# An mLSTM layer and a routed expert layer on one core: GpSimd's selects tied to VectorE's steps, with the statistics, totals, gates and filler matmuls rearranged

### What is the reference?

```python
# mixer, for each head; q from layernorm(x), k and v from the context
log_fg = log_sigmoid(fg); cs = [0, cumsum(log_fg)]
log_D = where(tril, cs[i+1] - cs[j+1], -inf) + ig.T
m = max(log_D, -1);  D = exp(log_D - m)
C = (q @ (k.T / sqrt(32))) * D
h = C / (max(|C.sum(-1)|, exp(-m)) + 1e-6) @ v
h = h * rsqrt(mean(h**2) + 1e-6)
x = x + h
# experts
xt = layernorm(x);  logits = xt @ w_router
top1 = argmax(softmax(logits));  gate = softmax(logits)[top1]
pos = running count of top1;  accepted = pos < 80
y = (silu(buf @ w_gate) * (buf @ w_up)) @ w_down
out = x + xt + where(accepted, y * gate, 0)
```

### Which lines change?

- GpSimd's select for chunk s + 3 waits, in even steps, for VectorE's scaled values of chunk s + 2, and in odd steps for the residual of that step.
- The column of ones beside the values becomes a column of KAPPA, and the floor of the totals is scaled once for each half (`scale_floor`); the totals then take two VectorE instructions, not three.
- Moments and statistics of pairs 0, 2 and 4 move to the odd steps 5, 9 and 13, ahead of the residual there. GpSimd's power on the row variances is taken once for four chunks, not for two.
- The gates are computed in matmuls of 128 tokens, not of 32.
- Two of ScalarE's value copies, the second half's logarithm and VectorE's `running_max(1)` come earlier; the diagonals of the last sequence come later.
- Filler matmuls (`warm`) stand at the start and between the last transposes; `counts(2)` stands ahead of `transpose_x1(NU - 2)`.

```diff
+    KAPPA = 1e-3 * float(HD) ** 0.5
...
-            nc.gpsimd.memset(ve[...][:, :, HD:H1], 1.0).then_inc(ones_set, 1)
+            nc.gpsimd.memset(ve[...][:, :, HD:H1], KAPPA).then_inc(ones_set, 1)
...
-            def row_scale(u):
-                pool.wait_ge(var_ready, u + 1)
-                v = rowsX[:, rows_of(u), D + 1]
-                nc.gpsimd.tensor_tensor(v, v, neghalf[:, 0:2], ALU.pow).then_inc(rstd_ready, 1)
+            def row_scale(q):
+                pool.wait_ge(var_ready, 2 * q + 2)
+                v = rowsX[:, q * CH:(q + 1) * CH, D + 1]
+                nc.gpsimd.tensor_tensor(v, v, neghalf[:, 0:CH], ALU.pow).then_inc(rstd_ready, 1)
             for s in range(NT):
                 if s % 2 == 0:
                     if s + 3 < NT:
+                        pool.wait_ge(vp_ready, n_state(s + 2))
                         mask_m(s + 3)
...
                 else:
-                    if s >= 5:
-                        row_scale((s - 5) // 2)
+                    if s in (7, 11, 15):
+                        row_scale((s - 7) // CH)
                     if s >= 9:
                         scatter_rows(s - 9)
                     if s + 3 < NT:
+                        if s >= 3:
+                            pool.wait_ge(norm_step, (s - 3) // 2 + 1)
                         mask_m(s + 3)
             scatter_rows(7)
             head_scale(NU - 1)
-            row_scale(NU - 2)
             scatter_rows(8)
             scatter_rows(9)
-            row_scale(NU - 1)
+            row_scale(B - 1)
...
             exp_args(0)
             copy_tok(0)
+            values(NT - 2)
+            values(NT - 1)
...
             decay_of(1, 0, NH)
-            values(NT - 2)
-            values(NT - 1)
+            softplus_ln(1)
             for s in range(NT):
...
-                if s == 0:
-                    softplus_ln(1)
...
-                if s in (5, 6):
-                    diagonals(s - 3)
+                if s in (5, 9):
+                    diagonals(2 + s // 9)
...
                 for i in range(2 * G):
-                    for t in range(HG):
-                        lo = n * P + t * HD
-                        last = nc.tensor.matmul(gate_bank[n // HN][t * HD:(t + 1) * HD, cols], qkT[:, i, lo:lo + HD],
-                                                wg[:, i, 0:2 * NH], start=(i == 0), stop=(i == 2 * G - 1))
+                    last = nc.tensor.matmul(gate_bank[n // HN][:, cols], qkT[:, i, chunk(n)], wg[:, i, 0:2 * NH],
+                                            start=(i == 0), stop=(i == 2 * G - 1))
...
+            def warm(k):
+                for _ in range(k):
+                    nc.tensor.matmul(pstate[:, 0:P], ident, ident, start=True, stop=True)
+
+            pe.wait_ge(warm_set, 1)
+            for _ in range(12):
+                nc.tensor.matmul(pstate[:, 0:P], dg[:, 0], dg[:, 0], start=True, stop=True)
             pe.wait_ge(cst_in, 16)
...
+            pe.wait_ge(state_ready, n_state(NT - 1))
+            counts(2)
+            warm(6)
             transpose_x1(NU - 2)
-            counts(2)
             router(NU - 2)
+            warm(7)
             transpose_x1(NU - 1)
             router(NU - 1)
+            warm(4)
             counts(3)
...
+            def scale_floor(f):
+                v = tok[:, f, :, 2 * R:3 * R]
+                V.tensor_scalar(v, v, KAPPA, KAPPA * NORM_EPS, ALU.mult, ALU.add).then_inc(floor_ready, 1)
...
                 link(V.scalar_tensor_tensor(out=n0, in0=t, scalar=-1.0, in1=t, op0=ALU.mult, op1=ALU.max))
-                link(V.tensor_tensor(n0, n0, f, ALU.max))
-                V.tensor_scalar(t, n0, NORM_EPS, 1e-3 * float(HD) ** 0.5, ALU.add, ALU.mult).then_inc(total_ready, 1)
+                V.scalar_tensor_tensor(out=t, in0=n0, scalar=KAPPA * NORM_EPS, in1=f, op0=ALU.add,
+                                       op1=ALU.max).then_inc(total_ready, 1)
...
                 if s == 1:
                     sum_log_forget(1)
+                    running_max(1)
                 if s == 2:
-                    running_max(1)
                     exp_arguments(1)
...
-                if s % 2 == 0 and s >= 4:
+                if s in (6, 10, 14):
                     moments((s - 4) // 2)
                 if s % 2 == 0 and s >= 2:
                     normalizer((s - 2) // 2)
-                if s % 2 == 0 and s >= 4:
+                if s in (6, 10, 14):
                     statistics((s - 4) // 2)
+                if s in (5, 9, 13):
+                    moments((s - 5) // 2)
+                    statistics((s - 5) // 2)
                 if s % 2 == 1 and 3 <= s < NT - 1:
                     residual((s - 3) // 2)
+                if s == 7:
+                    scale_floor(1)
```

More of the change, by code:

```diff
@@ L218, in build @@
         total_ready, wc_done, wc_ready = sem("total_ready"), sem("wc_done"), sem("wc_ready")
-        moments_ready = sem("moments_ready")
+        moments_ready, warm_set, floor_ready = sem("moments_ready"), sem("warm_set"), sem("floor_ready")
         gate_ready = sem("gate_ready")
@@ L363, in _ @@
             nc.gpsimd.memset(wr[:], 0.0).then_inc(zeros_set, 1)
-            nc.gpsimd.memset(ve[:].rearrange("p n (h d) -> p (n h) d", d=H1)[:, :, HD:H1], 1.0).then_inc(ones_set, 1)
+            nc.gpsimd.memset(ve[:].rearrange("p n (h d) -> p (n h) d", d=H1)[:, :, HD:H1], KAPPA).then_inc(ones_set, 1)
             pool.wait_ge(cst_in, 16)
@@ L389, in scatter_rows @@
                 pool.wait_ge(gate_ready, q + 1)
-                pool.wait_ge(rstd_ready, n // 2 + 1)
+                pool.wait_ge(rstd_ready, n // CH + 1)
                 if n == 0:
@@ L573, in exp_logits @@
                 a, z = GROUPS[q]
-                act.wait_ge(rstd_ready, z // 2)
+                act.wait_ge(rstd_ready, q + 1)
                 for n in range(a, z):
@@ L914, in _ @@
             V = nc.vector
+            V.memset(dg[:, 0], 0.0).then_inc(warm_set, 1)
             V.memset(wg[:], 0.0).then_inc(wg_ready, 1)
@@ L1081, in total @@
                 dve.wait_ge(hs_ready, 2 * u + 2)
+                dve.wait_ge(floor_ready, b // HB + 1)
                 n0 = small[:, 0]
@@ L1144, in norm_coefs @@
                 r = slice(f * HN, (f + 1) * HN)
-                dve.wait_ge(rstd_ready, (f + 1) * NU // 2)
+                dve.wait_ge(rstd_ready, (f + 1) * HB)
                 mean, rstd = (rowsX[:, r, D + i] for i in range(2))
@@ L1211, in _ @@
             scaled_values(1)
+            scale_floor(0)
             for s in range(NT):
```

### What does the profiler show before the change?

The page is one execution under the profiler, slowest core; times in us unless marked ns, Lnnn a source line. Parts: engine busy times, 40 slices in busy tenths (PEclk is TensorE's granted clock), DMA queues, the critical chain, the costliest instruction groups (busy, mean ns, idle before and its releaser), DMA issues.

```text
span 240.3 us, 9479 instructions
## 1 busy us (share of the span) xinstructions
PE 181.2 (75%) x3936; PEld 147.6 (61%) x3936; DVE 155.9 (65%) x427; ACT 105.8 (44%) x296; POOL 124.2 (52%) x126
## 2 busy tenths in 40 slices
PE   0898782855595685958773249899999999999980
PEld 0666662743374464747552149788888888888860
DVE  3775777857797799899795881255555556555540
ACT  2456776998576976595827340011111111111110
POOL 3131006310629443976879564336767576666752
PEclk9999687657599979797796556999999999999997
DMA  7999839256776977392017947758999999810100
GB/s 192 349 322 282 222 76 362 70 165 221 223 234 230 300 271 273 128 347 81 3 47 224 325 157 257 180 150 298 360 359 325 347 330 329 230 38 24 31 24 20
DMA packets 32426, 50.48 MB, mean 210 GB/s; under 512 B 5219, under 2 KB 17002, under 8 KB 32384
## 3 DMA queue, kind: packets, MB, share of 16 engines
q1 hardware_dynamic: 30080, 45.75, 60.8%
q0 software_dynamic: 2304, 4.12, 5.2%
HBM read 40.92 MB, written 9.58 MB: 210 GB/s over the span
## 4 chain that ended last, share of the span: by engine, by line
PE 48%; DVE 18%; issue 10%; ACT 7%; DMA 6%; SPq 6%; POOL 3%; POOLq 1%; ACTq 0%; DVEq 0%
PE pq L872 17%; PE pq L881 13%; DMA decay<-mrows 3%; DVE decay L1064 3%; PE pstate L890 3%; ACT decay L518 3%; POOL small L402 2%; DMA bias<-_L_xattn_fgate_bias_dram 2%; PE pown L751 2%; PE pearly L733 2%; SPq L261 2%; DVE hs L1120 2%; SPq L258 1%; PE pq L711 1%; PE pearly L856 1%
## 5 line engine op out<-in xcount | busy, mean ns | idle before, releaser
L630 ACT ACTIVATE qkT<-pq 128x160 f32<-128x160 f32 x32 | 9.7, 304 | 80.4 <-PE pq L872 76.1
L447 POOL DMA_INDIRECT out_dram<-qkT x32 | 29.2, 911 | 28.5 <-DVE qkT L1301 27.5
L518 ACT ACTIVATE decay<-decay,tok 128x128 f32<-128x128 f32 x128 | 39.7, 392 | 1.8 <-POOL decay L376 1.7
L402 POOL TENSOR_TENSOR small<-small,cst 128x16 f32<-128x16 f32 x8 | 23.8, 2978 | 31.2 <-DVE small L1094 31.2
L376 POOL TENSOR_SCALAR_AFFINE_SELECT decay<-decay 128x1024 f32<-128x1024 f32 x16 | 18.7, 1186 | 24.1 <-DMA decay<-mrows 23.7
L872 PE MATMUL pq<-qkT,W 128*64 128x80 f32 x704 | 29.3, 236 | 0.0
L440 POOL TENSOR_TENSOR qkT<-qkT 80x256 f32<-80x256 f32 x32 | 23.6, 738 | 6.9 <-DVE qkT L1278 6.3
L872 PEld LDWEIGHTS pq<-qkT,W 128*64 128x64 f32 x704 | 25.8, 138 | 2.1 <-issue 0.4
L1292 DVE TENSOR_TENSOR qkT<-pq,qkT 128x160 f32<-128x160 f32 x32 | 10.4, 325 | 24.9 <-ACT qkT L630 24.9
L711 PE MATMUL pq<-qkT 32*128 32x128 f32 x256 | 13.4, 330 | 14.4 <-DVE decay L1064 14.4
L881 PE MATMUL pq<-W,qkT 128*80 128x256 f32 x88 | 23.8, 394 | 0.0
(11 more groups left out here) (149 smaller groups left out, 378.9 us busy)
## 6 DMA issues: line engine op xcount, KB each, us to landing
decay<-mrows SPq DMA_DIRECT2D x16, 512.0 KB, 4.5
W<-in_L_ffn_w_gate_dram SPq DMA_DIRECT2D x22, 256.0 KB, 4.1
W<-in_L_ffn_w_up_dram SPq DMA_DIRECT2D x22, 256.0 KB, 4.3
W<-in_L_ffn_w_down_dram SPq DMA_DIRECT2D x22, 256.0 KB, 5.1
xbuf<-xinit SPq DMA_DIRECT2D x1, 2600.0 KB, 13.5
qkT<-xbuf SPq DMA_DIRECT2D x7, 325.0 KB, 7.9
out_dram<-ve SPq DMA_DIRECT2D x4, 512.0 KB, 3.8
rowsX<-in_x_dram SPq DMA_DIRECT2D x3, 512.0 KB, 7.3
```

The source lines that it names most:

```text
L402: nc.gpsimd.tensor_tensor(small[:, 4 + u % 2].rearrange("p c h -> p (c h)"), small[:, 2 + u % 2].rearrange("p c h -> p (c h)"), neghalf, A ...
L447: nc.gpsimd.indirect_dma_start(out=out_rows, out_offset=bass.IndirectOffsetOnAxis(ap=erow[0:C, d % NR, D + 3:D + 4].bitcast(U32), axis=0), ...
L518: last = nc.scalar.activation(v, v, ACT.Exp, bias=tok[:, f, c, r0 + h:r0 + h + 1])
```

### How fast was the old version?

| | |
|---|---|
| time, median of 3 runs | 244.08 us (243.9 to 246.0) |
| the profiled execution, its own time | 242.12 us |
| its span | 240.3 us |
| busy TensorE (matmul) | 181.2 us, 75% |
| busy VectorE | 155.9 us, 65% |
| busy GpSimd | 124.2 us, 52% |
| busy ScalarE | 105.8 us, 44% |
| granted TensorE clock, mean | 0.865 |

### Did it help?

The edit cost 4.7% of the run time.

The changed kernel takes 255.68 us (254.49 to 258.08, four runs) against 243.99 us (243.79 to 246.0). The ratio is 1.0472, with a 95% interval of 1.0378 to 1.0566: 11.7 us slower, where 7.5 us faster was forecast.

The account below looks back on a forecast made before the run. The sixteen chunk steps, about 43 to 128 us, were taken as set mainly by VectorE, with GpSimd and ScalarE in its waits. Terms 3 + 2 + 0.8 + 2.5 = 8.3 us off, a little held back: 236.5 us, range 231.5 to 241.5.

Parts of the forecast that it names:

- The 128-token gates give at most 0.3 us, because the input transfers bound that stage: First stage, gates in 128-token matmuls: at most 0.3 us won, since the input transfers were taken to bound that stage.
- Starting each select after a chosen VectorE operation brings 3 us back: Chunk loop: GpSimd selects moved under the scores' multiply; of 4.5 to 7 us lost on VectorE, 3 us return.
- Totals, statistics and earlier arithmetic, 2.5 us: Two-instruction totals and half the statistics before the residual: 2 us together; earlier value copies and gate arithmetic: 0.5 us.
- The end, 2.5 us: After the loop: counting before transposes removes a 1.58 us wait; warming matmuls speed transposes and 36 matmuls; together 2.5 us.
- The rival that was named: Loop: late selects delay ScalarE's exponentials 0.5 us in most of 13 steps, costing 6.5 us; 247 us; slower's chance 0.04.

### Why was the prediction wrong?

**The outcome.** The kernel became 11.7 us slower (243.99 to 255.68 us) where 236.5 us was forecast. The main cause is the gates in matmuls of 128 tokens: put alone into the kernel before, they make it 12.7 us slower (244.83 to 257.49 us). The second cause is the twelve filler matmuls at the start: without them the changed kernel takes 250.81 us, 4.9 us less. With both undone, all the rest of the change takes 238.84 us against 245.51 us. These add up nearly to the loss: 6.7 us won, 12.0 us lost to the gates (238.84 to 250.81 us) and 4.9 us to the fillers come to about 10 us lost.

**"The 128-token gates give at most 0.3 us, because the input transfers bound that stage": the step that failed.** The sum gave the wider form no price, and its reason did not hold. At the same clock of 1.2 GHz a chunk's gates take 0.56 us in 32 narrow instructions and 1.57 us in 8 wide ones, about 18 ns against 196 ns each; at 2.4 GHz they take 0.38 and 0.81 us. The multiply has only 16 columns to do, so by these rows what is paid for is putting the token columns in as weights: a load of 128 columns takes 334 ns in the mean and a new one starts only every 196 ns, while one of 32 columns takes 139 ns and, with four of them going to different column groups, a new one starts every 18 ns. A whole chunk with its transposes takes 2.45 us in place of 1.61 us. 16 times the 0.84 us between them are 13.4 us, by estimate, and the first multiply of the loop came 13.8 us later when the gates alone were changed. The fit is partly luck, since in the kernel before some chunks ran at 2.4 GHz and TensorE stood still between others, while in the changed kernel the granted clock stayed at 0.50 from 12 to 49 us. But the transfers hid little: even in the kernel before TensorE works without a gap from 25.5 to 33.4 us, so the stage was not bound by the input transfers alone. A stage bound by transfers hides an engine's extra work only up to its slack, and this was not looked for.

The Trainium skill, in "TensorE: Matmul & The Clock Gate", section on LDWEIGHTS, says that a weight load's time grows with its columns and not with its rows; the 334 and 139 ns, both for loads of 128 rows, agree in direction. In size they do not: by the formula there 128 columns would take about 107 ns at 1.2 GHz, an estimate, and these float32 loads take 334 ns. Its "TensorEngine Tiling (Array Packing)", under Key Properties, says that different tiles can load and multiply in parallel; the 0.56 us for 32 loads of 139 ns each agrees, since one after another they would take 4.4 us.

**The fillers at the start were left out of the sum.** They end before TensorE has any input, and so looked free. They are not: with them the kernel before takes 248.09 us instead of 245.57 us, and the rest of the change with narrow gates 248.57 us instead of 238.84 us. It is mostly not their work: fillers as many but of 16 by 8 columns, done in 0.81 us, cost about the same (247.55 us), and three of 512 columns, which keep TensorE busy about as long and raise the clock, take 240.46 us. What the 48 more instructions change is where TensorE waits for its own instructions. It stops at fixed places in the count of instructions, 126 or 127 weight loads apart, and each of the 45 longer stops in the traces ends 1.2 to 1.7 us after a 16 KB transfer of instructions has landed. With the 48 ahead such a stop of 2.63 us falls inside the counting matmuls, and VectorE waits 3.7 to 7.3 us for the counts in the loop in all five profiled kernels that have them, 0.3 to 2.3 us in the six that have none or a quarter. That the number of instructions costs is shown, and that it moves the stops. Why the moved stops cost 8.7 us stays open: their total does not order the kernels (all of TensorE's time without a visible reason is 14.3 us with the three wide fillers and 12.7 us with the small ones), and the longer waits for the counts make up only a part.

**"Starting each select after a chosen VectorE operation brings 3 us back": the mechanism was right, its worth was not.** The collisions went as forecast, the residual's add from 889 to 692 ns and the first instruction of the totals from 434 to 215 ns, and the multiply of the scores kept its length beside the selects (1,220 and 1,218 ns). But with narrow gates and no fillers at the start the kernel takes 238.84 us with waiting selects and 237.96 us with free ones: no difference that can be told. With the fillers the waits even cost, 248.57 against 242.66 us. The term of 3 us stood for operations of VectorE that are largely not on the path: from the first to the last multiply, without the fillers, the waiting selects make VectorE busy for 5.9 us less (67.9 to 62.0 us) and idle for 6.7 us more (7.8 to 14.5 us), mostly ahead of work that waits for GpSimd's power or for ScalarE. The Trainium skill, in the "GPSIMD Engine Reference" under Specifications, says that GpSimd shares its SBUF interfaces with VectorE and that instructions with two SBUF inputs contend; the trace agrees, since the multiply that reads one input from PSUM kept its 1.22 us throughout, while the residual's add of two SBUF inputs took up to 1.50 us beside a select and 0.69 us otherwise.

**Totals, statistics and earlier arithmetic, 2.5 us.** With narrow gates, no fillers at the start and free selects the kernel takes 237.96 us, 7.6 us less than before, and the loop 75.7 us, 6.3 us less. So this group, without the selects, is worth by these profiled executions more than twice what it was forecast to give, and that the median lands near the forecast of the whole change is luck: this term was too small by about what the selects' term was too large. Of the 6.3 us only 0.8 us are less busy time of VectorE (68.6 to 67.9 us); the rest is less waiting. Ahead of the residual it is 2.6 us in place of 5.0 us. And one wait of the kernel before, for ScalarE's logarithm of the second half's gates, is gone in the kernels that have this logarithm ahead of the loop, though earlier value copies and gate arithmetic were forecast to give 0.5 us together:

```profile
50.61 1.01 DVE L971 TENSOR_TENSOR W<-W 32x512 f32<-32x512 f32 x1 [3.07 <-ACT W L475]
```

How the 6.3 us divide among the parts wasn't measured by a run.

**The end, 2.5 us.** From the last multiply to the first expert it is 31.5 us before. With the changed order and fillers there, it is 28.3 us with narrow gates and no fillers at the start, right in size, but about 30 us when the selects are also free, and 33.3 us in the changed kernel. There the scattered rows landed 5.0 us after the last scatter's start (3.1 us where the part takes 28.3 us), TensorE stood idle for 2.25 us, and its last 20 filler instructions took 4.12 us at 1.2 GHz where they took 2.50 us before. So the faster transposes came in, and the term as a whole only in some kernels; what delays the rows is open.

**The rival that was named**, late selects that hold back ScalarE's exponentials, gave a time on the right side, 247 us, for the wrong reason: it has no part in the first stage, where most of the time went. In the loop the waits of the selects cost 5.9 us beside the fillers at the start and nothing that shows without them; whether that goes by the exponentials was not measured.

### What carries over to other kernels?

Before replacing several narrow matmuls by one wide one, compare what one block takes from its start to the next block's start; with few data columns the wide weight load is the price, and narrow ones side by side can be nearly three times faster (0.56 against 1.57 us here). Where a stage is bound by transfers, work out the slack of each other engine in it before calling added work free. A shorter operation gains nothing where its engine then waits. Instructions put ahead of a long stream aren't free even in an idle stretch: measure them with the same number and no work, and look at where the stream stops for its own instructions.

### What did the runs show of the hardware?

- TensorE can be busy all the time and stay at 1.2 GHz: with the wide gates its weight loads take 334 ns each from 13 to 43 us, with a granted clock of 0.50 and no gap from 20 to 43 us.
- The record of the granted clock reads 1.00 until its first entry. With the wide gates alone it does so from 0 to 62 us, while the 333 ns loads show 1.2 GHz for the first 44 us at least.
- 48 nearly empty instructions at the head of TensorE's stream, 0.81 us of work in an idle stretch, made a kernel of 238.84 us take 247.55 us.
- TensorE waited for its own instructions in the middle of the stream: 45 stops of 0.76 to 4.1 us in eleven traces, each ending 1.2 to 1.7 us after a 16 KB transfer of instructions had landed, at places 126 or 127 weight loads apart or a multiple of that.
- 32 float32 matmuls with weights of 128 rows by 32 columns and 16 columns of data went through in 0.56 us at 1.2 GHz and 0.38 us at 2.4 GHz; 8 with weights of 128 by 128, doing the same sums, took 1.57 and 0.81 us.
- The multiply that reads PSUM kept its 1.22 us beside GpSimd's selects; the residual's two operations, with both inputs in SBUF, went from 0.69 to as much as 1.57 us, and one of the totals from 0.18 to 2.22 us. A TENSOR_SCALAR with one tensor input (one decay diagonal of 128x128) also went from 0.28 to 1.14 us, while statistics (0.41 us) and reductions (0.70 us) of one input kept their length.
